# A macaron layer on one core: raw-row logits, two residual products, a new step order and spare products

**Profile.** One profiled execution on the slowest core, in us unless ns is written; L12 is line 12 of the kernel. 1 busy time (PEld: TensorE's weight loads), 2 busy tenths in 40 slices (PEclk: granted clock), 3 DMA queues, 4 the chain that ended last, 5 costly groups with the idle time before them and its releaser, 6 DMA issues. The chain is left out here.

```text
span 761.7 us, 11459 instructions
## 1 busy us (share of the span) xinstructions
PE 638.8 (84%) x4229; PEld 571.8 (75%) x4229; DVE 465.7 (61%) x1012; ACT 465.5 (61%) x831; POOL 207.8 (27%) x321
## 2 busy tenths in 40 slices
PE   6848999175798999999999999899985995379995
PEld 3437999153577888789789889889885895379994
DVE  5663500235686888988988988978989542631000
ACT  3314443048767898897997988988876352134440
POOL 6140011210121425226235145142231331130112
PEclk9959999678779999999999999999999998579998
DMA  6996970330100201201301211011011130834720
GB/s 196 337 301 210 344 238 24 105 125 28 55 29 0 70 28 43 97 1 43 98 2 42 98 42 43 28 43 42 1 42 42 36 133 14 286 115 130 262 92 24
DMA packets 48816, 74.07 MB, mean 97 GB/s; under 512 B 4614, under 2 KB 40539, under 8 KB 48696
## 3 DMA queue, kind: packets, MB, share of 16 engines
q1 hardware_dynamic: 44408, 59.84, 23.8%
q0 software_dynamic: 4352, 13.49, 5.0%
HBM read 62.45 MB, written 15.20 MB: 102 GB/s over the span
## 5 line engine op out<-in xcount | busy, mean ns | idle before, releaser
L1531 PE MATMUL bank<-zt_h,w_in_h 128*128 128x512 f32 x192 | 82.3, 428 | 14.7 <-ACT kv L1439 6.8
L1531 PE MATMUL bank<-yt_h,w_h 128*128 128x256 f32 x256 | 77.3, 302 | 8.3 <-DVE yt_l L1333 4.9
L1533 PE MATMUL bank<-zt_h,w_in_l 128*128 128x512 f32 x192 | 78.9, 411 | 0.0
L1532 PE MATMUL bank<-zt_l,w_in_h 128*128 128x512 f32 x192 | 78.8, 410 | 0.0
L916 PE MATMUL bank<-xdt,ring 128*128 128x160 f32 x512 | 76.8, 310 | 1.6 <-ACT hid L773 0.6
L916 PEld LDWEIGHTS bank<-xdt,ring 128*128 128x128 f32 x512 | 74.2, 199 | 2.7 <-issue 1.8
L1531 PE MATMUL bank<-w_h,ht_h 128*128 128x256 f32 x256 | 74.6, 291 | 0.4 <-DVE ht_l L1340 0.4
L929 PE MATMUL bank<-hid,ring 128*128 128x160 f32 x512 | 72.5, 300 | 1.5 <-DVE idx_s L710 0.7
L1532 PE MATMUL bank<-yt_l,w_h 128*128 128x256 f32 x256 | 73.2, 286 | 0.0
L1533 PE MATMUL bank<-yt_h,w_l 128*128 128x256 f32 x256 | 72.9, 285 | 0.0
L737 DVE SCALAR_TENSOR_TENSOR xo<-bank,gate,xg 128x256 f32<-128x256 f32 x20 | 9.3, 482 | 103.8 <-PE bank L941 103.8
(11 more groups left out here) (245 smaller groups left out, 1600.6 us busy)
## 6 DMA issues: line engine op xcount, KB each, us to landing
ring<-in_L_ffn_w SPq DMA_DIRECT2D x32, 1024.0 KB, 7.8
xc<-in_L_attn_x SPq DMA_DIRECT2D x8, 512.0 KB, 4.3
zb<-x_mid SPq DMA_DIRECT2D x8, 512.0 KB, 4.9
z_mid<-zb POOLq DMA_DIRECT2D x8, 512.0 KB
zr<-z_mid SPq DMA_DIRECT2D x16, 256.0 KB, 2.8
xr<-x_mid SPq DMA_DIRECT2D x16, 256.0 KB
out<-xq POOLq DMA_DIRECT2D x16, 256.0 KB, 4.2
xc<-in_L_attn_W SPq DMA_DIRECT2D x4, 512.0 KB, 6.8
```

What stands on the lines that cost most here:

```text
L1531: T.matmul(out, left[0], right[0], start=start, stop=False)
L1532: T.matmul(out, left[0], right[1], start=False, stop=False)
L1533: return T.matmul(out, left[1], right[0], start=False, stop=stop)
```

**Timings so far.**

| | before |
|---|---|
| time, median of 3 runs (lowest to highest) | 762.57 us (762.26 to 764.51) |
| time of the profiled execution, its span | 763.36 us, 761.7 us |
| granted TensorE clock, mean of the profiled execution | 0.921 |
| PE, PEld, DVE, ACT, POOL busy | 638.8, 571.8, 465.7, 465.5, 207.8 us |

**Reference program.**

```python
x = x + 0.5 * ffn(layernorm(x), gate_w, gate_b, w1, b1, w2, b2)
x = x + attn(layernorm(x), Wq, Wk, Wv, Wa, Wg, Wo, ln1_scale, ln1_bias, W1, b1, W2, b2, ln2_scale, ln2_bias)
x = x + 0.5 * ffn(layernorm(x), gate_w, gate_b, w1, b1, w2, b2)

def ffn(tokens):                     # 8 experts, 160 slots each, 1024 hidden
    probs = softmax(tokens @ gate_w + gate_b); e = argmax(probs)
    # tokens past the 160th of an expert are dropped; gate = the chosen probability
    return gate * (gelu(dispatch @ w1[e] + b1[e]) @ w2[e] + b2[e])

def attn(x):                         # a gated linear recurrence along the sequence, complex
    q, k, v, g, a = x @ Wq, x @ Wk, x @ Wv, x @ Wg, x @ Wa   # a: 512 wide, real and imaginary
    a = sigmoid(|a|) * exp(i * angle(a));  h_t = a_t * h_(t-1) + k_t * v_t
    y = real((q * h * silu(g)) @ Wo)
    y = layernorm(y + x) * ln1_scale + ln1_bias
    return layernorm(gelu(y @ W1 + b1) @ W2 + b2 + y) * ln2_scale + ln2_bias
```

**Modification.** Six edits in one. (1) The attention's logits come from the rows as they are, with weights whose mean is taken out (`gate_c`), and are scaled by the row's deviation afterwards; the step `next_norm` and its buffer go. (2) The residual of the down product: the rows are now scaled by ln1_scale when they are turned, so the residual is two products with an identity in place of three with a scaled diagonal, and W1 is no longer scaled. (3) The loading of the fourth expert's weights waits for the first two gathers. (4) Spare products (`keep_busy`) stand between the routing steps of both halves. (5) `z_norm` reports each tile, and `z_turn` turns tile by tile. (6) The three step lists are new, with three rounds of the loop in place of two. One `turn_out` moves into the last `down`.

```diff
-FIRST_FULL, LAST_FULL = 3, 5
+FIRST_FULL, LAST_FULL = 2, 5
...
 STEPS = (
-    (3, "load_z", 0), (-1, "rotate", 0), (-2, "up", 5), (-3, "logits", 1), (-1, "gated", 0), (-2, "gelu", 5),
-    (-2, "up", 6), (1, "z_norm", 0), (-2, "next_norm", 0), (-2, "up", 7), (-2, "gelu", 6), (0, "project", 3),
...
+    (-2, "up", 5), (-1, "turned_back", 0), (1, "z_norm", 0), (0, "fold", 2), (0, "load_quarter", 0),
+    (-1, "scan", 0), (0, "project", 3), (-1, "scan", 1), (-2, "gelu", 4), (-2, "gelu", 5), (-2, "split", 4),
+    (-1, "rotate", 0), (-2, "next_turn", 0), (0, "read", 3), (-1, "back", 0), (-2, "split", 5), (-2, "up", 6),
+    (0, "project", 4), (-2, "up", 7), (-1, "gated", 0), (0, "read", 4), (0, "fold", 4), (-1, "gated", 1),
...
+                if first and e == GE - 1:
+                    sp.wait_ge(xg_in[0], 16)
+                    sp.wait_ge(xg_in[1], 16)
                 sp.dma_start(w1_of(s), ew1[e].rearrange("(k p) f -> p k f", p=P)).then_inc(w_in[s], 16)
...
+            def keep_busy(n):
+                for _ in range(n):
+                    T.matmul(bank[1][:], cst["ones_h"][:], cst["iota_p"][:, 0:BT // CT, :].rearrange("p a b -> p (a b)"),
+                             start=True, stop=True)
...
                 row_back(1)
+                keep_busy(10)
                 count(1, routes[1])
+                keep_busy(14)
                 list_tokens(1, routes[1])
+                keep_busy(7)
                 list_rows(1, routes[1])
             else:
+                keep_busy(8)
                 count(0, routes[0])
+                keep_busy(30)
                 list_tokens(0, routes[0])
+                keep_busy(8)
                 list_rows(0, routes[0])
+            keep_busy(5)
...
             def mix_split(b, q):
-                V.tensor_tensor(yt_l[:], turn_n[:].rearrange("p (k n) -> p k n", k=KD), yt_h[q][:].bitcast(F32),
-                                ALU.subtract).then_inc(yt_ready, 1)
+                for k in range(KD):
+                    V.scalar_tensor_tensor(yt_l[:, k, :], turn_n[:, k * QW:(k + 1) * QW], cst["ln1s"][:, k:k + 1],
+                                           yt_h[q][:, k, :].bitcast(F32), ALU.mult, ALU.subtract).then_inc(yt_ready, 1)
...
-            def next_norm(b, q):
-                act.wait_ge(rstd[2], b.n * 2 + (q + 1))
-                wait(act, x3t_ready, b.n * 2 + q)
-                norm_rows_act(x3, xo, cst["mean_rstd"][:, tiles(b, q), 1], shq[1], QT, x3_ready)
...
             def z_turn(b, j):
-                pe.wait_ge(z_ready, b.n + 1)
                 for k in range(KD):
                     wait(pe, proj_read[k], b.n * 7)
-                    for t in range(JT):
+                for t in range(JT):
+                    pe.wait_ge(z_ready, JT * b.n + t + 1)
+                    for k in range(KD):
...
                         part = o[:, k * P:(k + 1) * P]
-                        T.matmul(part, yt_h[q][:, k, c], scale_h[:, k, :], start=False, stop=False)
-                        T.matmul(part, yt_h[q][:, k, c], scale_l[:, k, :], start=False, stop=False)
-                        ins = T.matmul(part, yt_l[:, k, c], scale_h[:, k, :], start=False, stop=k == KD - 1)
+                        T.matmul(part, yt_h[q][:, k, c], ident_r[:], start=False, stop=False)
+                        ins = T.matmul(part, yt_l[:, k, c], ident_r[:], start=False, stop=k == KD - 1)
...
             def logits(b, q):
-                                       cst["gate_w"][:, k, :], start=k == 0, stop=k == KD - 1)
+                                       cst["gate_c"][:, k, :], start=k == 0, stop=k == KD - 1)
```

More of the change, by code:

```diff
@@ L71 @@
[L71 to L75, removed]
@@ L81 @@
[L81 to L85, removed]
@@ L86 @@
[L86 to L90, removed]
@@ L96 @@
[L96 to L100, removed]
@@ L101 @@
-    (3, "load_quarter", 0), (2, "scan", 0), (1, "up", 4), (1, "gelu", 4), (2, "scan", 1), (1, "split", 4),
+    (0, "load_z", 0), (0, "z_stats", 0), (1, "load_z", 0), (2, "load_z", 0), (0, "z_norm", 0), (0, "z_turn", 0),
+    (0, "z_low", 0), (0, "project", 0), (0, "read", 0), (1, "z_stats", 0), (0, "project", 1), (0, "read", 1),
+    (0, "project", 2), (0, "read", 2), (0, "fold", 1), (0, "project", 3), (1, "z_norm", 0), (2, "z_stats", 0),
+    (0, "project", 4), (0, "read", 3), (0, "fold", 2), (0, "read", 4), (0, "fold", 4), (0, "square", 0),
@@ new lines @@
+    (0, "size", 0), (0, "project", 5), (0, "read", 5), (0, "root", 0), (0, "gate_half", 0), (0, "fold", 5),
+    (1, "z_turn", 0), (0, "denominator", 0), (1, "z_low", 0), (1, "project", 0), (1, "project", 1),
+    (0, "inverse", 0), (0, "gate", 0), (3, "load_z", 0), (1, "read", 0), (0, "tangent", 0), (0, "tangent", 1),
+    (0, "phase", 0), (1, "read", 1), (1, "fold", 1), (1, "project", 2), (0, "rounding", 0), (1, "read", 2),
+    (0, "turns", 0), (1, "fold", 2), (0, "turned_back", 0), (0, "scan", 0), (0, "scan", 1), (0, "rotate", 0),
@@ new lines @@
+    (0, "gated", 0), (0, "gated", 1), (1, "project", 3), (1, "project", 4), (1, "read", 3), (0, "wo", 0),
+    (1, "read", 4), (1, "fold", 4), (2, "z_norm", 0), (0, "back", 0), (0, "load_quarter", 0), (1, "square", 0),
+    (1, "size", 0), (1, "root", 0), (1, "gate_half", 0), (0, "mix_stats", 0), (1, "project", 5), (1, "read", 5),
+    (0, "mix_norm", 0), (3, "z_stats", 0), (0, "mix_turn", 0), (0, "wo", 1), (4, "load_z", 0),
+    (1, "denominator", 0), (1, "fold", 5), (1, "inverse", 0), (0, "mix_split", 0), (1, "gate", 0), (2, "z_turn", 0),
@@ new lines @@
+    (0, "up", 0), (0, "gelu", 0), (0, "up", 1), (0, "gelu", 1), (2, "z_low", 0), (2, "project", 0),
+    (1, "tangent", 0), (2, "read", 0), (0, "up", 2), (0, "load_quarter", 1), (0, "gelu", 2), (0, "up", 3),
+    (0, "gelu", 3), (0, "split", 0), (0, "split", 1), (2, "project", 1), (0, "mix_stats", 1), (1, "tangent", 1),
+    (0, "split", 2), (0, "split", 3), (0, "down", 0), (1, "phase", 0), (1, "rounding", 0), (2, "read", 1),
+    (2, "project", 2), (0, "mix_norm", 1), (1, "turns", 0), (2, "fold", 1), (0, "out_stats", 0), (0, "out_norm", 0),
@@ L102 @@
+    (0, "mix_turn", 1), (0, "mix_split", 1), (0, "up", 4), (2, "read", 2), (1, "load_quarter", 0),
+    (1, "load_quarter", 1),
 )
 STEPS = (
-    (3, "load_z", 0), (-1, "rotate", 0), (-2, "up", 5), (-3, "logits", 1), (-1, "gated", 0), (-2, "gelu", 5),
-    (-2, "up", 6), (1, "z_norm", 0), (-2, "next_norm", 0), (-2, "up", 7), (-2, "gelu", 6), (0, "project", 3),
-    (0, "read", 3), (-2, "split", 5), (-2, "next_turn", 0), (0, "square", 0), (-2, "split", 6), (-1, "gated", 1),
-    (0, "project", 4), (0, "size", 0), (-2, "logits", 0), (-1, "wo", 0), (-2, "down", 1), (-2, "gelu", 7),
@@ L115 @@
[L115 to L119, removed]
@@ new lines @@
+    (0, "project", 4), (-2, "up", 7), (-1, "gated", 0), (0, "read", 4), (0, "fold", 4), (-1, "gated", 1),
+    (-2, "gelu", 6), (-2, "logits", 0), (-1, "wo", 0), (0, "project", 5), (-2, "split", 6), (-2, "down", 1),
+    (-2, "gelu", 7), (-2, "split", 7), (-1, "mix_stats", 0), (0, "square", 0), (0, "read", 5), (0, "size", 0),
+    (0, "root", 0), (0, "denominator", 0), (-1, "mix_norm", 0), (0, "inverse", 0), (0, "fold", 5),
+    (-1, "mix_turn", 0), (0, "load_quarter", 1), (1, "z_turn", 0), (-2, "out_stats", 1), (-1, "wo", 1),
@@ new lines @@
+    (-1, "mix_split", 0), (-1, "up", 0), (-1, "up", 1), (-2, "out_norm", 1), (1, "z_low", 0), (1, "project", 0),
+    (0, "tangent", 0), (0, "gate_half", 0), (0, "gate", 0), (-1, "gelu", 0), (-1, "gelu", 1), (-1, "split", 0),
+    (-1, "split", 1), (1, "read", 0), (-1, "up", 2), (-1, "up", 3), (0, "tangent", 1), (-1, "gelu", 2),
+    (-1, "split", 2), (-1, "gelu", 3), (2, "z_stats", 0), (-1, "split", 3), (1, "project", 1), (-1, "mix_stats", 1),
+    (0, "phase", 0), (1, "read", 1), (0, "rounding", 0), (-2, "next_turn", 1), (-1, "down", 0), (1, "fold", 1),
@@ L122 @@
+    (-1, "mix_norm", 1), (-1, "mix_turn", 1), (0, "turns", 0), (-1, "out_stats", 0), (-1, "mix_split", 1),
+    (-2, "logits", 1), (3, "load_z", 0), (1, "project", 2), (1, "read", 2), (-1, "out_norm", 0), (-1, "up", 4),
 )
 LAST_STEPS = (
-    (-4, "rotate", 0), (-5, "up", 5), (-6, "logits", 1), (-4, "gated", 0), (-5, "gelu", 5), (-5, "up", 6),
-    (-2, "z_norm", 0), (-5, "next_norm", 0), (-5, "up", 7), (-5, "gelu", 6), (-3, "project", 3), (-3, "read", 3),
-    (-5, "split", 5), (-5, "next_turn", 0), (-3, "square", 0), (-5, "split", 6), (-4, "gated", 1),
@@ L129 @@
[L129 to L133, removed]
@@ L134 @@
-    (-5, "out_stats", 1), (-4, "up", 2), (-4, "gelu", 1), (-4, "gelu", 2), (-4, "up", 3), (-4, "gelu", 3),
-    (-2, "z_low", 0), (-2, "project", 0), (-5, "out_norm", 1), (-4, "split", 0), (-4, "split", 1),
-    (-4, "mix_stats", 1), (-4, "split", 2), (-4, "split", 3), (-4, "down", 0), (-2, "project", 1), (-2, "read", 0),
-    (-5, "next_norm", 1), (-1, "z_stats", 0), (-3, "tangent", 1), (-3, "phase", 0), (-4, "mix_norm", 1),
-    (-3, "rounding", 0), (-2, "read", 1), (-4, "out_stats", 0), (-4, "mix_turn", 1), (-3, "turns", 0),
```

(153 more changed lines are left out.)

59 lines of the change are left out of this document (12 added, 47 removed).

**After the run.** Faster: a run takes 3.4% less time than it did.

| | before | after |
|---|---|---|
| time, median of 4 runs (lowest to highest) | 763.54 us (762.26 to 764.99) | 737.70 us (734.92 to 738.63) |
| ratio, 95% interval | | 0.9661 [0.9634, 0.9687] |
| time of the profiled execution, its span | 763.36 us, 761.7 us | 737.40 us, 735.6 us |
| granted TensorE clock, mean | 0.921 | 0.949 |
| PE, DVE, ACT, POOL busy | 638.8, 465.7, 465.5, 207.8 us | 638.0, 472.7, 453.5, 194.8 us |

The rows that answer to the earlier trace rows, groups by line from 220 to 560 us of the changed kernel (columns as there): of the three residual products two are left, with records as long as before, and the ACT group that normalised the rows for the logits is gone.

A forecast was written before the change was run, and what follows sets the result against it. TensorE was taken to bind narrowly between about 220 and 580 us, with ACT and DVE nearly full. Sum: 762.6 - 14 (products, normalisation) - 8 (filling) - 4 (weights held back) - 1 (spare products) = 735.6, say 735 us; range 715 to 754 us.

The forecast's parts named there:

- TensorE bounds the middle, and the engines must get lighter or be better ordered: From 220 to 580 us TensorE binds narrowly (busy 38.03 of 40 us); PE, ACT and DVE must all get lighter or better ordered.
- Two products in place of three and no normalisation on ACT: 14 us: Residual and logits: 64 products of 276 ns (17.7 us of PE) and 18.8 us of ACT go; 14 us counted.
- DVE has room for some 4 us more: DVE gets one or two short operations more per quarter, some 4 us in all, and has room for them.
- A better filling: 8 us: Pipeline filling, PE busy 13.10 us from 180 to 200 us: finishing block 0 first and turning rows by tile gains 8 us.
- Holding the fourth weights back: 4 us: First expert half: DVE's 8.3 us wait for gathered rows, which share DMA engines with the weights, shrinks; 4 us counted.
- Spare products: 1 us net: Spare products between routing steps should raise TensorE's clock, 0.61 from 660 to 680 us; gain of 1 us net.
- The risk that was named: Second routing: 30 spare products between count and listing, on the path to the gather, may finish after the data they bridge to.
- The other side: the order leaves TensorE busy for 87% in place of 95%, near 766 us: Steady loop: the new order costs about 30 us over 360 us and eats the gain; slower by over 0.3%: 0.06.

**Why the prediction was right, and which of its reasons were not.**

The main cause is the new order of the steps, together with rows that need no normalising before they are turned: with all the other edits and the lists of before the kernel took 767.6 us, 0.44% more than before, and with the new lists 737.7 us; the new lists with the normalisation put back took 795.3 us. What in the lists does most, the steps' order or the third round of the loop, wasn't tried apart. The prediction of 735 us was right in direction and size, but its sum credits work taken out with what the order won, and that it came within 3 us is in part luck: the filling and the draining gave more than was counted, and the spare products took time in place of giving it.

*TensorE bounds the middle, and the engines must get lighter or be better ordered.* Right, but both are needed at once. TensorE's load counts: with a third residual product put back, 64 in all, the five blocks from the second to the seventh `yo` (the gated output that each block writes once) took 264.4 us in place of 259.7. The load that the change took out became time only in the new order. From before to after, these five blocks went from 267.8 to 259.7 us, TensorE was busy for 6.5 us less in them (250.0 against 256.5), and from 270 to 540 us it waited as little as before (10.4 against 10.7 us). With the lists of before and all the other edits it had less work too, but waited for 18.8 us, 15.4 of them for DVE to read the logits of the quarter before and for ACT, and the five blocks took 270.9 us. The 40 products taken out of them are 4.5 us of the 6.5 by their spacing; where the rest comes from wasn't traced. The filling, the last block and the draining gave the other 18.7 us of the 26.8 by which the attention got shorter.

*Two products in place of three and no normalisation on ACT: 14 us.* This is the step that failed, as a size and as a cause. The 17.7 us of TensorE came from the record's length, 0.276 us; products start 0.11 us after each other, so 64 are 7.2 us, and putting 64 back cost 5.5 us (8.4 us of attention in its trace, with 2.3 us less in a first half that the edit doesn't touch). The Trainium skill's page "Perfetto Trace Analysis" warns, in its opening note, that matmul busy time is a bad metric for how close a kernel is to roofline, because matmuls are pipelined. This trace agrees that they are, with records of 0.276 us at a spacing of 0.11 us. The normalisation isn't worth its 18.8 us either: put back just ahead of the turning, in the new order, it cost 57.6 us, and TensorE stood for 50.8 us waiting for normalised rows (3.2 us for raw rows in the changed kernel). Other places for it in the new lists weren't tried. With the old lists its removal, together with the rest, was worth nothing. Raw rows let the new order turn them where it does; the two edits have no prices that add up.

*DVE has room for some 4 us more.* Low: DVE's busy time went up by 7.0 us (465.7 to 472.7), and the place matters. The rounding remainder of the turned rows went from one DVE operation of 688 ns to two of 477 ns, and ACT's copy ahead of it from one of 595 to two of 466 ns; both lie between TensorE's turning and its next products. That this is why the old order got no faster (blocks 0.8 us longer at an equal number of products) is argued from these rows, and wasn't tried by itself.

*A better filling: 8 us.* Right, and low: 5.8 us up to the first block's `yo` and 4.5 in the next interval; with the old lists and all the other edits neither was won. The draining after the last `yo`, which the prediction didn't count, gave 6.4 us more, of which the old lists kept 1.7.

*Holding the fourth weights back: 4 us.* About right: without it the kernel took 741.0 us in place of 737.7, though the intervals of the two overlap. It brought the list of rows for the scatter 6.4 us forward, and lost 4.3 us of that to a wait for the fifth expert's weights, which are queued behind the fourth's and the attention's and were issued at 81.8 us, against 79.6 without it.

*Spare products: 1 us net.* Wrong in sign: without them the kernel takes 733.9 us. The risk that was named came true: the 30 before the listing end after their data is there, and the list of rows for the gather comes 2.6 us later. The second half is 0.5 us shorter without them; in this pair of traces the first half is 2.3 us shorter, but kernels whose first halves are alike differ by that much, so where the rest of the 3.8 us lies stays open.

*The other side: the order leaves TensorE busy for 87% in place of 95%, near 766 us.* It didn't: from 270 to 540 us TensorE was busy for 95.9% of the time after and 95.8% before. It was still the right thing to fear: two kernels close to this one, the old lists with one step moved and the new lists with the normalisation back, took 809.7 and 795.3 us.

**What to carry to other kernels.**

Price work that is taken from a pipelined engine by the spacing of starts, not by the length of records: here 0.11 us against 0.276. In a loop in which several engines, each running its steps in order, are 87 to 96% busy, ask which waits a shorter chain of steps would let you move; the edit may be worth nothing in the old order and much in a new one, so time it in both. Put spare work for the clock only where the engine would wait longer than the spare work takes, and where what follows isn't held up by something else.

**What was not expected of the hardware.**

TensorE's granted clock from 36 to 60 us was 0.93 of full with the spare products and 0.57 without, and the first 32 products of the experts took 4.58 us against 7.28; still the kernel without them was no slower there, for the weights came no sooner: the fifth expert's first product started at 93.1 us with the spare products and at 92.5 without. In the second half the spare products ended at 642.2 us, TensorE then waited 2.8 us for the gathered rows, and the first 32 products took 6.29 us all the same, at a granted clock of 0.73, against 4.35 for the next 32 at 1.00, the upper of its two levels. Without the spare products they took 7.12 us, at 0.64: the spare work won 0.8 us there and lost 2.6 on the way to the gather.

Products with 128 moving columns start 0.11 us apart, and those with 256 columns 0.12 us (370.75, 370.87, 370.99 us in the trace of before): halving the columns saved almost nothing. The Trainium skill's "TensorE: Matmul & The Clock Gate", section "LDWEIGHTS (loading the stationary operand)", puts a weight load at its columns over 1.2 ns, an estimate of 107 ns for 128 columns. The spacing agrees with one such load per product, but the records of these loads are 0.19 us long, and no run here varied the weights, so that this sets the spacing isn't shown.
